# The once-only fold between attention and the expert layer: transposes of the down table first, means inside the covariance product, another order for the last scales

### What is the reference?

```python
x = x + attn(layernorm(x), ...)
x2 = layernorm(x)
q = x2 @ w_q                                   # 256 -> 2048 = 2 * 8 heads * 128
mean, var = q.mean((0, 1)), q.var((0, 1))      # over all 8192 tokens, per column
q = (q - mean) * rsqrt(var + 1e-5) * gamma + beta
sim = einsum("pbnhd,hkpd->pbnhk", q.reshape(...), keys)     # 2 * 8 * 64 scores
# top 8 of each side, top 8 of their sums: 8 experts of 4096 for each head
h = softmax(scores) * gelu(x2 . down[expert])
x = x + sum(h * up[expert])
```

### What does the change do?

Four things are done in `fold`. The 16 chunks of `down` go first on PE, ACT and DVE, through three banks of their own, and the first three are transposed before the scale is known; keys and w_q come after them. The loads of gamma and beta go last in the queue and have their own semaphore. The means become column 257 of the covariance product, which goes bank by bank for one group of 128 columns of q instead of two; a one-column copy takes the mean from the bank. The round trip for the scale of `up` is issued by TensorE after the third of four banks of the folded matrix, and the first quarter of `up` is split before the magnitude of `mf` is taken.

```diff
-        LOADS = 5
+        LOADS = 3
...
-            sp.dma_start(gam[:], ...).then_inc(s_ld, 16)
-            sp.dma_start(bet[:], ...).then_inc(s_ld, 16)
             sp.dma_start(route[:], c_route).then_inc(s_ld, 16)
+            sp.dma_start(gam[:], ...).then_inc(s_lg, 16)
+            sp.dma_start(bet[:], ...).then_inc(s_lg, 16)
...
 # scalar: down chunks from turn[j % 3] first, then keys and w_q, then
+            for j in range(3):
+                product(j)
+            act.wait_ge(s_us, 1)
+            up_high(0)
+            product(3)
+            up_high(1)
+            up_high(2)
+            act.wait_ge(s_ms, 1)
+            nc.scalar.activation(m_w[:, 0], mf[:], ACT.Copy, scale=scl[:, 2:3]).then_inc(s_mh, 1)
+            up_high(3)
...
 # tensor
-            largest(0)
+            for j in range(NDT):
+                c, l4 = j % EG, j // EG
+                if j == 3:
+                    largest(0)
+                if j >= 3:
+                    pe.wait_ge(s_dl, j - 2)
+                for i in range(4):
+                    last = nc.tensor.transpose(turn[j % 3][:, i * P:(i + 1) * P],
+                                               stage[:, l4 * 4 + i, c * P:(c + 1) * P], ident[:])
+                last.then_inc(s_de, 1)
             pe.wait_ge(s_ld, 16 * LOADS)
...
-            for j in range(NWT):
+            for g in range(QG):
                 b = free()
-                for i in range(2):
-                    g = j * 2 + i
-                    for c in range(EG):
-                        last = nc.tensor.matmul(b[:, i * E:(i + 1) * E], fq[:, c, g * KD:(g + 1) * KD], cc[:, c, :],
-                                                start=c == 0, stop=c == EG - 1)
+                for c in range(EG):
+                    last = nc.tensor.matmul(b[:, 0:E + 1], fq[:, c, g * KD:(g + 1) * KD], cc[:, c, :],
+                                            start=c == 0, stop=c == EG - 1)
                 take(last)
-            b = free()
-            for g in range(QG):
-                for c in range(EG):
-                    last = nc.tensor.matmul(b[:, g:g + 1], fq[:, c, g * KD:(g + 1) * KD], mcol[:, c:c + 1],
-                                            start=c == 0, stop=c == EG - 1)
-            take(last)
...
                 last.then_inc(s_mm, 1)
-            largest(1)
+                if j == 2:
+                    largest(1)
...
 # vector
-            for j in range(NWT):
-                if j == 0:
-                    dve.wait_ge(s_ea, BY_ACT)
-                nc.vector.tensor_tensor(yw[:, j % 2]..., full()[:], wt[:, j * 2:j * 2 + 2, :]..., ALU.mult).then_inc(s_ev, 1)
+            dve.wait_ge(s_ea, BY_ACT)
+            for g in range(QG):
+                b = full()
+                nc.vector.tensor_tensor(yw[:, g % 2], b[:, 0:E], wt[:, g, :], ALU.mult)
+                nc.vector.tensor_copy(mean[:, g:g + 1], b[:, E:E + 1]).then_inc(s_ev, 1)
                 dve.drain()
-                nc.vector.tensor_reduce(var[:, j * 2:j * 2 + 2], yw[:, j % 2], AX.X, ALU.add)
+                nc.vector.tensor_reduce(var[:, g:g + 1], yw[:, g % 2], AX.X, ALU.add)
             dve.drain()
             nc.vector.tensor_scalar(var[:], var[:], 0.0, LN_EPS, ALU.max, ALU.add).then_inc(s_v, 1)
-            nc.vector.tensor_copy(mean[:], full()[:, 0:QG]).then_inc(s_ev, 1)
             dve.wait_ge(s_pw, 2)
+            dve.wait_ge(s_lg, 32)
...
             scale(2, 1).then_inc(s_us, 1)
+            dve.drain()
+            up_low(0)
             dve.wait_ge(s_mf, 4)
             magnitude(mf[:].rearrange("p a b -> p (a b)"))
...
-            for j in range(NUP):  # up_low(j), with the low part of m_w at j == 1
+            up_low(1)
+            up_low(2)
+            dve.wait_ge(s_mh, 1)
+            nc.vector.scalar_tensor_tensor(m_w[:, 1], mf[:], scl[:, 2:3], m_w[:, 0], ALU.mult, ALU.subtract)
+            up_low(3)
```

More of the change, by code:

```diff
@@ L954, in fold @@
         wt = sb("wt", [P, QG, E])
-        yw = sb("yw", [P, 2, 2, E])
+        yw = sb("yw", [P, 2, E])
         gam = sb("gam", [P, QG])
@@ L959, in fold @@
         mrow = sb("mrow", [1, E])
-        cc = sb("cc", [P, EG, E])
+        cc = sb("cc", [P, EG, E + 1])
         var = sb("var", [P, QG])
@@ L979, in fold @@
         bank = [ps(f"fb{i}", [P, 512]) for i in range(4)]
+        turn = [ps(f"ft{i}", [P, 512]) for i in range(3)]
         ps_mx = ps("ps_mx", [P, 512])
         s_ld = sem("f_ld")
+        s_lg = sem("f_lg")
         s_pe = sem("f_pe")
@@ L1015, in _ @@
             sp.dma_start(kn[:], keys.rearrange("h k p d -> k h p d")).then_inc(s_ld, 16)
-            sp.dma_start(gam[:], gamma.rearrange("(g p) -> p g", p=P), allow_slow_non_contiguous=True).then_inc(s_ld, 16)
-            sp.dma_start(bet[:], beta.rearrange("(g p) -> p g", p=P), allow_slow_non_contiguous=True).then_inc(s_ld, 16)
             sp.dma_start(route[:], c_route).then_inc(s_ld, 16)
+            sp.dma_start(gam[:], gamma.rearrange("(g p) -> p g", p=P), allow_slow_non_contiguous=True).then_inc(s_lg, 16)
+            sp.dma_start(bet[:], beta.rearrange("(g p) -> p g", p=P), allow_slow_non_contiguous=True).then_inc(s_lg, 16)
             sp.wait_ge(s_de, NDT)
@@ L1032, in _ @@
         def _(act):
+            act.wait_ge(s_ds, 1)
+            for j in range(NDT):
+                act.wait_ge(s_de, j + 1)
+                c, l4 = j % EG, j // EG
+                nc.scalar.activation(down_t[:, 0, c, l4 * 4:l4 * 4 + 4, :].rearrange("p a b -> p (a b)"),
+                                     turn[j % 3][:], ACT.Copy, scale=scl[:, 0:1]).then_inc(s_dh, 1)
             for j in range(NKEYT):
@@ L1041, in _, with product @@
                                      ACT.Copy).then_inc(s_ea, 1)
[L1043 to L1050, removed]
+            def product(j):
                 act.wait_ge(s_mm, j + 1)
@@ L1053, in _, with up_high @@
                 nc.scalar.activation(mf[:, c, half * 512:(half + 1) * 512], bank[j][:], ACT.Copy).then_inc(s_mf, 1)
-            act.wait_ge(s_us, 1)
-            for j in range(NUP):
-                if j == 1:
-                    act.wait_ge(s_ms, 1)
-                    nc.scalar.activation(m_w[:, 0], mf[:], ACT.Copy, scale=scl[:, 2:3]).then_inc(s_mh, 1)
+            def up_high(j):
                 ls = slice(j * ELO // NUP, (j + 1) * ELO // NUP)
                 nc.scalar.activation(up_s[:, 0, ls], stage[:, ls], ACT.Copy, scale=scl[:, 4:5]).then_inc(s_uh, 1)
+            for j in range(3):
[8 more added lines that the diff above has]
+            up_high(3)
         @block.tensor
@@ L1101, in _ @@
                 take(last)
[L1103 to L1110, removed]
             b = free()
@@ L1200, in _ @@
             nc.vector.tensor_scalar(mcol[:], cacc[:, :, E], 1.0 / TOKENS, None, ALU.mult).then_inc(s_v, 1)
+            for j in range(NDT):
+                dve.wait_ge(s_dh, j + 1)
+                c, l4 = j % EG, j // EG
+                nc.vector.scalar_tensor_tensor(down_t[:, 1, c, l4 * 4:l4 * 4 + 4, :].rearrange("p a b -> p (a b)"),
+                                               turn[j % 3][:], scl[:, 0:1],
+                                               down_t[:, 0, c, l4 * 4:l4 * 4 + 4, :].rearrange("p a b -> p (a b)"),
+                                               ALU.mult, ALU.subtract).then_inc(s_dl, 1)
             dve.wait_ge(s_ld, 16 * LOADS)
@@ L1208, in _ @@
             dve.drain()
[L1209 to L1216, removed]
             nc.vector.tensor_copy(cacc[:, 1, 0:P], full()[:, 0:P]).then_inc(s_ev, 1)
@@ L1221, in _ @@
             b = full()
-            nc.vector.scalar_tensor_tensor(cc[:], cacc[:, :, 0:E], 1.0 / TOKENS,
+            nc.vector.tensor_copy(cc[:, :, E], mcol[:])
+            nc.vector.scalar_tensor_tensor(cc[:, :, 0:E], cacc[:, :, 0:E], 1.0 / TOKENS,
                                            b[:, 0:EG * E].rearrange("p (c e) -> p c e", e=E),
@@ L1225, in _ @@
             dve.drain().then_inc(s_v, 1)
-            for j in range(NWT):
-                if j == 0:
-                    dve.wait_ge(s_ea, BY_ACT)
-                nc.vector.tensor_tensor(yw[:, j % 2].rearrange("p a b -> p (a b)"), full()[:],
-                                        wt[:, j * 2:j * 2 + 2, :].rearrange("p a b -> p (a b)"), ALU.mult).then_inc(s_ev, 1)
+            dve.wait_ge(s_ea, BY_ACT)
[3 more added lines that the diff above has]
+                nc.vector.tensor_copy(mean[:, g:g + 1], b[:, E:E + 1]).then_inc(s_ev, 1)
                 dve.drain()
-                nc.vector.tensor_reduce(var[:, j * 2:j * 2 + 2], yw[:, j % 2], AX.X, ALU.add)
+                nc.vector.tensor_reduce(var[:, g:g + 1], yw[:, g % 2], AX.X, ALU.add)
             dve.drain()
             nc.vector.tensor_scalar(var[:], var[:], 0.0, LN_EPS, ALU.max, ALU.add).then_inc(s_v, 1)
-            nc.vector.tensor_copy(mean[:], full()[:, 0:QG]).then_inc(s_ev, 1)
             dve.wait_ge(s_pw, 2)
+            dve.wait_ge(s_lg, 32)
```

(7 more changed lines are left out.)

### What does the profiler show before the change?

One profiled execution on the slowest core, in us unless ns is written; L12 is line 12 of the kernel. 1 busy time (PEld: TensorE's weight loads), 2 busy tenths in 40 slices (PEclk: granted clock), 3 DMA queues, 4 the chain that ended last, 5 costly groups with the idle time before them and its releaser, 6 DMA issues.

```text
span 3222.8 us, 105016 instructions
## 1 busy us (share of the span) xinstructions
PE 2912.0 (90%) x39299; PEld 2091.5 (65%) x39299; DVE 2871.4 (89%) x8365; ACT 1608.2 (50%) x2421; POOL 2254.3 (70%) x2961
## 2 busy tenths in 40 slices
PE   5888888888888756599999999999999999999999
PEld 2333444344343335378888888888888888888888
DVE  4889898889898846599999999999999999999996
ACT  3333333333433222366666656666666666666664
POOL 4889999989998810366666666666666666676664
PEclk8899999899999876699999999999999999999999
DMA  4233323333222221000000000000000000000000
GB/s 148 83 102 105 94 89 94 98 94 104 94 88 89 79 61 52 17 19 19 21 22 23 17 21 22 22 18 21 22 22 17 21 22 22 17 21 22 22 15 15
DMA packets 118569, 157.74 MB, mean 49 GB/s; under 512 B 15168, under 2 KB 82656, under 8 KB 117568
## 3 DMA queue, kind: packets, MB, share of 16 engines
q1 hardware_dynamic: 118208, 152.10, 15.5%
HBM read 105.92 MB, written 33.55 MB: 43 GB/s over the span
## 4 chain that ended last, share of the span: by engine, by line
DVE 43%; DVEq 8%; issue 6%; PE 2%; POOL 0%; POOLq 0%
DVE uh L1795 8%; DVE stage L1808 8%; DVE i L1737 6%; DVEq L1799 4%; DVE vl L1798 4%; DVE s L1728 4%; DVE vl L1800 3%; DVE ecode L1776 3%; DVE pos L1751 2%; DVE vl L1801 1%; DVEq L1746 1%; DVE top L1745 1%; DVE ey L1815 1%; DVEq L1765 1%; PE ps_o L1686 0%
## 5 line engine op out<-in xcount | busy, mean ns | idle before, releaser
L1504 POOL TENSOR_TENSOR gp<-stage,gp 128x512 f16<-128x512 f32 x512 | 592.2, 1162 | 543.8 <-DVE uh L1795 295.1
L1661 PE MATMUL ps_h<-ext,down_t 128*128 128x128 f16 x4096 | 716.6, 220 | 0.6 <-ACT stage L1570 0.6
L1662 PE MATMUL ps_h<-ext,down_t 128*128 128x128 f16 x4096 | 715.2, 220 | 0.0
L1663 PE MATMUL ps_h<-ext,down_t 128*128 128x128 f16 x4096 | 715.1, 220 | 0.0
L404 POOL TENSOR_TENSOR prod<-state,q_s 128x512 f32<-128x512 f32 x512 | 643.5, 1269 | 91.9 <-DVE state L708 91.4
L873 PE MATMUL o_ps<-prod,red 128*128 128x512 f32 x1024 | 567.5, 639 | 107.3 <-DVE og L638 105.4
L1686 PE MATMUL ps_o<-up_s,gp 128*128 128x256 f16 x2048 | 559.0, 273 | 26.4 <-POOL gp L1504 23.9
L1579 ACT ACTIVATE gp<-stage 128x512 f16<-128x512 f32 x512 | 321.2, 627 | 519.3 <-DVE stage L1808 519.1
L1688 PE MATMUL ps_o<-up_s,gp 128*128 128x256 f16 x2048 | 558.4, 273 | 0.0
L1687 PE MATMUL ps_o<-up_s,gp 128*128 128x256 f16 x2048 | 558.4, 273 | 0.0
L708 DVE TENSOR_TENSOR_SCAN state<-fb,carry,kv 128x512 f32<-128x512 f32 x320 | 401.1, 1267 | 48.4 <-POOL prod L404 38.0
(11 more groups left out here) (228 smaller groups left out, 5657.2 us busy)
## 6 DMA issues: line engine op xcount, KB each, us to landing
v_d<-v_dram SPq DMA_DIRECT2D x192, 256.0 KB
v_s<-v_p SPq DMA_DIRECT2D x192, 64.0 KB, 2.0
x_in<-in_L_attn_x SPq DMA_DIRECT2D x16, 512.0 KB, 4.0
v_dram<-v_f SPq DMA_DIRECT2D x16, 512.0 KB, 3.1
x_res<-in_L_attn_x SPq DMA_DIRECT2D x16, 512.0 KB, 6.0
x2t_dram<-x2t SPq DMA_DIRECT2D x16, 512.0 KB, 3.5
x_dram<-x SPq DMA_DIRECT2D x16, 512.0 KB, 4.4
exs<-x2t_dram SPq DMA_DIRECT2D x64, 128.0 KB, 2.2
```

The lines of the kernel that those rows point to most:

```text
L1504: nc.gpsimd.tensor_tensor(gp[i][:, 1, :, ts], gh[i][:, j], gp[i][:, 0, :, ts], ALU.subtract).then_inc(s_gl, 1)
L1661: nc.tensor.matmul(out_k, down_t[:, 0, c, l, :], xt[i][:, 0, c, :], start=c == 0, stop=False)
L1662: nc.tensor.matmul(out_k, down_t[:, 0, c, l, :], xt[i][:, 1, c, :], start=False, stop=False)
L1663: last = nc.tensor.matmul(out_k, down_t[:, 1, c, l, :], xt[i][:, 0, c, :], start=False, stop=c == EG - 1)
```

### How fast was the old version?

| what | value |
|---|---|
| time of the profiled execution | 3224.59 us |
| its span in the profile | 3222.8 us |
| busy over the span: PE, DVE, ACT, POOL | 90%, 89%, 50%, 70% |
| first instruction of `fold`, first load of `experts` | 1173.95 us, 1288.79 us |
| 1196 to 1217 us (chunks of `down`): PE busy, DVE busy, granted clock | 14.11 us, 12.21 us, 0.59 |
| 1225 to 1245 us (products with w_q): the same | 19.86 us, 10.23 us, 0.89 |
| 1245 to 1260 us (folded matrix): the same | 12.87 us, 10.51 us, 0.50 |
| 1260 to 1290 us (scales and splits): the same | 6.24 us, 24.26 us, 0.50 |

### Did it help?

New time over old: 0.9937, so faster.

The changed kernel takes 3204.4 us (median of four runs, 3203.19 to 3206.78), the kernel before 3224.28 us on the same chip (3223.76 to 3224.72): ratio 0.9937, 95% interval 0.9925 to 0.9950. The gain of 19.9 us is half as large again as the 13.1 us forecast, and the time lies under the forecast range of 3206.5 to 3217.

A forecast was written before the change was run, and what follows sets the result against it. The prediction took the chain of waits through fold, which stands alone between two stages, as the bound. Gains of 9 (chunks and load), 2.6 (products) and 1.5 us (end) sum to 13.1: 3224.2 - 13.1 = 3211.1 us, range 3206.5 to 3217.

The forecast's parts named there:

- The turnover of the banks: Chunks of down in fold: three chunks instead of two per 2.68 us round of ScalarE, VectorE, TensorE; 7.1 us less.
- the load that is no longer waited for: Before the chunks of down in fold: the 2.3 us wait for the last load goes, since down needs no load.
- VectorE would be saturated by three chunks in 2.68 us: Chunks of down: at about 0.8 us a chunk, three chunks in a round leave VectorE just unsaturated.
- VectorE becomes the limit of the product with the covariance: Covariance products in fold: VectorE needs about 1.05 us a group, 16.8 us against 13.8, so 3 us are lost.
- the wait of 7.3 us for the means shrinks to 1.5 for GpSimd's power: Behind the covariance products: the means' wait goes, GpSimd's power shows some 1.5 us; about 2.6 us net for the products.
- The end: End of fold: a 2.33 us quarter of up partly fills VectorE's 5.45 us wait, TensorE halts some 2 us; net 1.5 us.
- If TensorE, waiting for VectorE, lost its clock in the product: Covariance products: a group costs 1.73 us instead of 1.05, time about 3219 us; no chance of its own given.
- Slower only if the expert stage changes its rhythm: Unchanged expert stage: 0.3 us more in each of 64 tiles costs 19 us, giving 3230 us; slower by over 0.2%: chance 0.02.

### Why was the prediction too small?

The main cause of the outcome is the third bank for the transposes of `down`. With two banks instead of three and all else changed, the kernel took 3212.11 us instead of 3204.4, and the stretch from the copy of the first scale to the first product with the covariance 31.7 us instead of 22.1: 9.7 of the 19.1 us that `fold` lost. The new products with the means inside gave 4.4 us, the new order and the loads 3.5, the end 1.5. The bank gives in two ways, and the prediction counted one. It turns three chunks over in a round instead of two, and by this TensorE waits so little that its granted clock goes to 1.00 in the middle of the chunks, where with two banks it stayed at 0.50 through all of them.

Step by step, each against its measured size:

- *The turnover of the banks, 7.1 us, and the load that is no longer waited for, 2.3 us, together 9.* Measured 13.1 us (35.20 to 22.07). This is the step that failed, by 4.1 us: it priced the round, and all that TensorE does behind it, at the old clock. The round was taken over at its old length of 2.68 us, with TensorE's part of it at 1.97 us for eight transposes. It measured 2.22 us for three chunks, with 1.32 us for eight transposes. That makes the chunks 0.8 us shorter than forecast (7.9 instead of 7.1 us), though the clock was still 0.57 over the first 5.2 us of them. The transposes of keys and w_q and the outer product behind the chunks gained 1.8 us more at clock 0.97 (10.27 against 12.03 us with two banks): the prediction had no such term. The rest is in order and loads, worth 3.5 us by themselves, with two banks, against 2.3 forecast: 2.2 us are the load wait, and 1.2 us lie behind the chunks, where the keys now begin 1.6 us before VectorE ends the last chunk. The chunks themselves took 19.70 us in either order.
- The prediction asked only whether VectorE would be saturated by three chunks in 2.68 us. The same question for TensorE leads to the clock: at 1.97 us for eight transposes, the twelve of three chunks take about 2.9 us (an estimate), so at the old clock it would have no wait left. In the trace it did 16 transposes in 3.34 us without a gap at the start of the chunks, and then the clock was up.
- That the clock does this and is no mere by-product was tested without the third bank: with two idle transposes ahead of each wait, the two-bank kernel was 3.6 us shorter in this stretch (28.10 against 31.73 us), the clock 0.79 instead of 0.50 in the chunks, and a round of two chunks went from 2.68 to 2.22 us. The Trainium skill says in TensorE: Matmul & The Clock Gate (Part 1: The HAM clock gate) that the throttled state is the default and that activity lifts it. The traces agree, with 0.50 where TensorE waits 0.7 us in each chunk pair of 2.68, and 1.00 where it waits less than 0.3 us in each round of 2.22. The Trainium skill says in Part 4 (PE-mode transpose) of the same page that the high clock does not engage for transposes. Here the measurement decides: 16 chunks of nothing but f32 transposes ran at 1.00 when three banks were put alone into the kernel before.
- *VectorE becomes the limit of the product with the covariance at 1.05 us a group, 3 us lost, and the wait of 7.3 us for the means shrinks to 1.5 for GpSimd's power; net 2.6 us.* The part gave 4.4 us, and both of its terms were off, in opposite directions. VectorE is the limit, as forecast, but at 0.91 us a group, and from the first product to the last sum nothing was lost: 17.2 us against 17.3. The wait for the power was 3.08 us, twice the forecast. So the wait gave 4.2 us and not 5.8, and that the net came out as near as it did is in part luck. Of the 0.14 us by which a group was too dear, half is that each operation was taken too long (0.41, 0.42 and 0.15 us make 0.98); the other half is that two of the three starts come some 0.08 us before the end of the instruction ahead (0.33 us from the multiplication to the copy) and one 0.09 us behind it, so a sum of durations is too long. With the old products put back, the stretch up to gamma was 24.9 us again, against 20.5.
- *The end: 1.5 us from a quarter of `up` in VectorE's wait, less TensorE's halt.* Measured 1.5 us (43.80 to 42.26 from gamma to the first load of `experts`), and in the way forecast: VectorE reached the magnitude of `mf` 1.0 us later, and was done 2.5 us sooner from there.
- *If TensorE, waiting for VectorE, lost its clock in the product, 3219 us.* It did not: 1.00 from 1209.0 to 1222.6 us, with TensorE busy 12.39 of 13.60 us. The figure does not follow from its own terms either: 16 groups at 1.73 instead of 1.05 us are 10.9 us more, which gives 3222. The prediction asked where waits might take the clock away and not where fewer waits might give it, though the chunks at 0.59 stood in the table before it.
- *Slower only if the expert stage changes its rhythm.* It took 1934.0 and 1933.9 us in the two traces; with the same code it took 1930.5 to 1935.6 us in the traces of the four other kernels, so it does move by a few us.
- The measured sizes are 13.1 + 4.4 + 1.5 = 19.1 us, 3205.1. The other 0.8 us of the 19.9 is less than what the unchanged attention stage differs by between two traces (1.6 us). The range was too narrow for a sum with a term that hung on the clock, when only a loss of clock had been considered.

Left open: how often the second half of `fold` meets the lower clock. With three banks alone in the kernel before, the products and means took 3.2 us more than without them, at a clock of 0.51 and 0.53 in their slow parts, and the whole kernel gained 6.8 us where the chunk stretch gained 8.8; only one trace of it was taken. Nor do the runs say how the third bank's 9.7 us would divide if the clock were the same.

### What carries over to other kernels?

When a change makes TensorE wait less in a stretch where its granted clock is at the lower level, price that stretch and the one behind it at both levels: here raising the clock gave 3.6 us by itself, where the third bank, which raised it too, gave 9.7. A round through three engines is shortened by one more bank until one of them has no idle time left, so look for the engine that becomes the limit and take its pace from the distance between starts, not from the sum of durations. Small products done one column at a time (32 of them, 9 us) are cheap to add as a column of a product that is done anyway.

### What did the runs show of the hardware?

- Work that nobody reads can shorten the time: 28 added transposes took 3.6 us off the stretch by raising the granted clock from 0.50 to 0.79 in the chunks and to 1.00 behind them, where it had been 0.56 for 6.3 us before it rose.
- Waits of about a microsecond went with a fall of the clock: in the kernel before, the chunks of `down` began at 0.99, TensorE waited 1.19, 0.90 and then 0.71 us for each next pair, and behind the first 4.5 us the clock was 0.50.
- In products of one column the clock fell: it was 1.00 in the products of 256 columns ahead of them and 0.53 to 0.70 on average in the means (7.49 us in the kernel before, 9.60 us with three banks alone), although the profile shows TensorE busy 7.36 and 9.49 us of these stretches. In the folded matrix, products of 64 columns that began at 0.50, it stayed at 0.50 for 13.9 us with TensorE shown busy all the time. So a busy TensorE in the profile does not by itself say which clock it has.
- VectorE's instructions overlap a little: 0.41 us operations with no wait between them were followed by the next start after 0.33 us.
